# Layer 1: the ratio written back into the num bank and added to the rows from there by VectorE, and bf16 parts of the rows for every block

## The chip, the cores and the metric

The kernel runs on all 8 cores of one Trainium2 chip, each with its own part of the data and no talk between them. A core has five engines that run their own instruction lists and wait for each other by semaphores: TensorE (PE, with its weight loads shown apart as PEld), VectorE (DVE), ScalarE (ACT), GpSimd (POOL) and SyncE (SP), which issues the DMAs. The metric is the device time in microseconds of the slowest core. Before the change three timed runs gave 992.38, 993.0 and 995.12 us, median 993.0.

## The reference

The input x has the shape (2, 256, 256, 384). Two layers run one after the other, each `x = x + conv(gn(x))`. gn normalises each of 32 groups of 12 channels over all pixels. conv is, with box sums padded by zeros:

```python
s = box_sum(v, axis=2, w=5)                      # over 5 pixels of a row
num = box_sum(s * s, axis=3, w=20)               # over 20 channels
d = box_sum(box_sum(v * v, axis=2, w=5), axis=3, w=20)
return nan_to_num(num / (d * norm), nan=1.0)     # norm: how many pixels the 5-box held
```

## The kernel before, in words

A core takes a slab of 132 neighbouring channels of one image (layer 0 uses them to make 120 channels, layer 1 makes 108 from these). It cuts the 256 image rows into 16 tiles and each tile into 4 blocks of 4 rows, so a layer has 64 blocks (`NBLOCK`); blocks are numbered q = 0 to 63 in layer 0 and 64 to 127 in layer 1. First all tiles are read and the group statistics are taken (to about 120 us), then layer 0 runs over its 64 blocks (to about 568 us), while VectorE also takes the statistics of what it has made, and after a short turn layer 1 runs (from about 582 us).

A block goes through four sums on TensorE. `squares_summed` sums the squares of the centred rows over pixels into `t_ps`, and in the same step turns pixels and channels. `rows_summed` does the same with the rows into `s_ps`. `den_summed` sums three bf16 parts of the turned squares (top, mid, low) over channels into `den_ps`. `num_summed` sums the squared row sums over channels into `num_ps`. The order on TensorE, for block q, is: squares of q+1, den of q, rows of q+1, num of q.

The other engines stand between these sums. ScalarE takes `top` from t_ps (L460), 1/den by a logarithm and an exponential (L509, L515), the squares of the rows (L450) and `sT` from s_ps (L468). VectorE cuts `mid` from t_ps (L843), improves 1/den in two instructions (`approach` L799, which writes back into den_ps, and `refine` L808), and `weigh` (L821) multiplies it with num_ps; the ratio then stands in SBUF, in one of three buffers (`recip`, in the trace "shared"). GpSimd cuts `low` from `mid` (L387) and `add_ratio` (L379) adds the ratio to the rows in place. SyncE stores a finished tile when `rows_out` has counted its blocks.

The rows sum goes one of two ways. Most blocks take the f32 rows as they are: 8 matmuls in f32. Blocks for which `in_thirds(q)` holds take the rows as three bf16 parts, 24 matmuls: the upper half of each f32 word, `rows_mid` (`cut_rows_mid`, L361: the rows less that half) and `rows_low` (`cut_rows_low`, L369: rows_mid less its own upper half), both cut by GpSimd into two buffers each. `in_thirds` is true in both layers for odd blocks from the eleventh of the layer on.

The order on every engine is that of the program, written out by loops over q. GpSimd's loop for block q is: low of q+1, rows_low of q+2, add of q, rows_mid of q+3. TensorE's `num_summed(q)` waits until block q-1 was weighed, `den_summed(q)` until q-1 was refined and `low` is there, `rows_summed(q)` for rows_low.

Of the kernel before, what the change touches and what calls it, by code (L numbers as in the profile page):

```python
# [66 lines left out]
def similarity_layers_kernel(nc, x, bands_w, bands_c, shares, out):  # L67
# [28 lines left out]
    with ExitStack() as ctx:  # L96
# [92 lines left out]
        def place(q):  # L189

            visit, e = divmod(q, BLOCKS)
            return q // NBLOCK, tiles[tile_of(visit) % SLOTS][:, e * BSEG:(e + 1) * BSEG, :]
# [56 lines left out]
        def in_thirds(q):  # L249

            if q < NBLOCK:
                return q % 2 == 1 and q >= CENTRED_VISITS * BLOCKS + 2
            return q % 2 == 1 and q >= NBLOCK + CENTRED_VISITS * BLOCKS + 2

        def thirds_until(q):
            return sum(in_thirds(p) for p in range(q + 1))
# [26 lines left out]
        with nc.Block() as block:  # L283
# [51 lines left out]
            def _(pool):  # L335
# [34 lines left out]
                                            ).then_inc(rows_low_cut, 1)  # L370

                def add_ratio(q):
                    layer, rows = place(q)
                    n = OUT[layer]
                    ratio = out_view(recip[q % RECIPS], layer).rearrange("p (s c) -> p s c", c=n)
                    for part in pieces(q, LAST):
                        segs = slice(part.start * PSEG, part.stop * PSEG)
                        pool.wait_ge(weighed, q + (part.stop if q in LAST else 1))
                        nc.gpsimd.tensor_tensor(rows[:, segs, 0:n], rows[:, segs, 0:n], ratio[:, segs, :],  # L379
                                                ALU.subtract).then_inc(rows_out, 1)  # L380

                def cut_low(q):
                    n = IN[q // NBLOCK]
# [7 lines left out]
                for layer in range(LAYERS):  # L391
                    start, end = layer * NBLOCK, (layer + 1) * NBLOCK
                    centre(start)
                    centre(start + 1)
                    cut_low(start)
                    centre(start + 2)
                    for q in range(start, end):
                        if q + 1 < end:
                            cut_low(q + 1)
                        if q + 3 < start + CENTRED_VISITS * BLOCKS:  # L400
                            centre(q + 3)
                        if q + 2 < end and in_thirds(q + 2):
                            cut_rows_low(q + 2)
                        add_ratio(q)
                        if q + 3 < end and in_thirds(q + 3):
                            cut_rows_mid(q + 3)

            @block.scalar
            def _(act):
# [140 lines left out]
            def _(pe):  # L550
# [123 lines left out]
                def num_summed(q):  # L674
# [3 lines left out]
                    pe.wait_ge(s_taken, q + 1)  # L678
                    if q == 0:
                        pe.wait_ge(extra_taken, 3)  # L680
                    else:
                        pe.wait_ge(weighed, q)
                    for b in range(2):
                        for s in range(PSEG):
                            pixels = slice(b * BANK + s * P, b * BANK + (s + 1) * P)
# [21 lines left out]
            def _(dve):  # L707
# [101 lines left out]
                                                       ).then_inc(refined, 1)  # L809

                def weigh(q):
                    layer = q // NBLOCK
                    if layer == 0:
                        dve.wait_ge(num_whole, q + 1)
                    else:
                        dve.wait_ge(num_done, q + 1)
                    for part in pieces(q, LAST):
                        sums, over = (v[:, part, :] for v in (both_banks(num_ps, layer),
                                                              out_halves(recip[q % RECIPS], layer)))
                        dve.wait_ge(refined, q + (part.stop if q in LAST else 1))  # L820
                        nc.vector.scalar_tensor_tensor(over, sums, TINY, over, ALU.add, ALU.mult  # L821
                                                       ).then_inc(weighed, 1)

                def whole_den(q):
                    dve.wait_ge(den_done, 2 * q + 2)
# [56 lines left out]
                for layer in range(LAYERS):  # L882
# [9 lines left out]
                    for q in range(start, end):  # L892
# [8 lines left out]
                        refine(q)  # L901
                        if layer == 0:
                            whole_num(q)
                        weigh(q)
                        if layer == 0:
                            measure_share(visit, e, True)
                            k = q - BLOCKS * (EARLY[1] + 1)
# [66 lines left out]
```

## Time and profile before

| | before |
|---|---|
| timed runs, us | 992.38, 993.0, 995.12 |
| profiled execution, us | 995.14 |
| its span on the slowest core, us | 993.3 (cores from 989.3) |
| PE busy, us | 853.0 (86%), 9698 matmuls |
| PEld busy, us | 834.2 (84%) |
| VectorE busy, us | 783.4 (79%) |
| ScalarE busy, us | 732.4 (74%) |
| GpSimd busy, us | 739.1 (74%) |
| the chain that ended last | PE 83%, DMA 10%, VectorE 4% |

The shares are means over stages of different kinds: in the first 100 us TensorE has nothing to do but wait for the data. The rows further down are therefore read by stretch. In a row that goes by time, the number at its start is microseconds from the start of the span, the second is how long the instruction or the group of equal instructions took, and a bracket at its end says how long the engine had been idle before, and who ended that. Matmuls are pipelined, so that rows of PE overlap; the starts of weight loads (PEld) show best when TensorE goes on to the next sum. "L379" is line 379 of the kernel before.

### The profile page before, as it was taken

Reading aid. Unit: us, or ns where it says so; the run is one execution under the profiler, and the core shown is the slowest. Engines: PE = TensorE matmul, PEld = TensorE weight load, DVE = VectorE, ACT = ScalarE, POOL = GpSimd, SP = SyncE. Lnnn points to the kernel's source line nnn. Section 1 sums busy time; section 2 is a strip of 40 time slices with the busy share of each in tenths; the row PEclk is TensorE's granted clock in tenths of the full one; section 3 lists DMA queues with packets and bytes.
Section 4 is the critical chain, followed back from the end, with each engine's and each line's share of the span. In section 5 each row is a group of like instructions: output and inputs, shape, how many; then the busy total and the mean of one; then the engine's idle time right before and its main releaser. Section 6 shows DMA issues by size and latency. Waiting matters only on the chain.

```text
span 993.3 us, 23465 instructions; the slowest of 8 cores (989.3 to 993.3 us)
## 1 busy us (share of the span) xinstructions
PE 853.0 (86%) x9698; PEld 834.2 (84%) x9698; DVE 783.4 (79%) x1084; ACT 732.4 (74%) x1247; POOL 739.1 (74%) x390
## 2 busy tenths in 40 slices
PE   0000499999999999999999889999999999999997
PEld 0000289999999999999999779999999999999996
DVE  4778868988989988988999966676677777777776
ACT  0000089888888888888886369888888889888874
POOL 0000178788988888898888579688888899888887
PEclk9999999999999999999999899999999999999999
DMA  9999402344444555200000002444444444211224
GB/s 277 331 332 333 150 2 88 111 142 154 150 159 165 176 176 175 89 2 1 2 2 2 1 1 89 176 171 170 165 165 166 175 165 166 86 81 78 89 89 175
DMA packets 9897, 129.80 MB, mean 131 GB/s; under 512 B 1216, under 2 KB 1472, under 8 KB 2240
## 3 DMA queue, kind: packets, MB, share of 16 engines
q1 hardware_dynamic: 9792, 128.31, 35.8%
q8 instruction: 77, 1.26, 0.5%
q14 instruction: 28, 0.23, 0.1%
HBM read 74.24 MB, written 54.07 MB: 129 GB/s over the span
## 4 chain that ended last, share of the span: by engine, by line
PE 83%; DMA 10%; DVE 4%; issue 1%; SPq 1%; ACT 1%; POOL 0%; POOLq 0%; DVEq 0%; ACTq 0%
PE num_ps L686 23%; PE t_ps L613 22%; PE s_ps L649 21%; PE den_ps L669 15%; DMA tile<-x_dram 6%; DMA band_c<-bands_c_dram 4%; DVE stats L723 1%; PE t_ps L566 1%; PE num_ps L559 1%; SPq L300 1%; DVE mid L843 0%; DVE den_ps L799 0%; DVE shared L808 0%; PE den_ps L597 0%; DVE extra_scale L745 0%
## 5 line engine op out<-in xcount | busy, mean ns | idle before, releaser
L379 POOL TENSOR_TENSOR tile<-tile,shared 128x960 f32<-128x960 f32 (+1 forms) x129 | 272.6, 2114 | 111.3 <-DVE shared L821 111.3
L387 POOL TENSOR_TENSOR low<-mid 128x1024 bf16<-128x1024 f32 (+3 forms) x131 | 242.9, 1855 | 13.9 <-DVE mid L843 13.9
L686 PE MATMUL num_ps<-band_c,sT 128*128 128x120 f32 (+1 forms) x2048 | 252.4, 277 | 0.0
L613 PE MATMUL t_ps<-band_w,square 128*128 128x130 f32 (+1 forms) x2048 | 250.8, 275 | 1.7 <-DVE mid L843 1.6
L686 PEld LDWEIGHTS num_ps<-band_c,sT 128*128 128x128 f32 (+1 forms) x2048 | 240.1, 193 | 0.1
L613 PEld LDWEIGHTS t_ps<-band_w,square 128*128 128x128 f32 (+1 forms) x2048 | 237.6, 187 | 2.8 <-DVE mid L843 1.8
L843 DVE SCALAR_TENSOR_TENSOR mid<-t_ps,rvar_col,top 128x1024 f32<-128x1024 f32 (+3 forms) x131 | 164.7, 1259 | 82.6 <-ACT top L460 82.3
L460 ACT ACTIVATE top<-t_ps,rvar_col 128x512 bf16<-128x512 f32 (+1 forms) x256 | 174.7, 687 | 64.6 <-PE t_ps L613 50.3
L723 DVE BATCH_NORM_STATS2 stats<-tile 128x6 f32<-128x384 f32 (+3 forms) x357 | 166.7, 522 | 27.5 <-DMA tile<-x_dram 27.5
L799 DVE SCALAR_TENSOR_TENSOR den_ps<-den_ps,shared 128x960 f32<-128x960 f32 (+1 forms) x129 | 143.0, 1109 | 52.0 <-ACT shared L515 50.8
L509 ACT ACTIVATE shared<-den_ps 128x480 f32<-128x480 f32 (+1 forms) x254 | 131.6, 550 | 55.1 <-DVE den_ps L828 55.1
L669 PE MATMUL den_ps<-band_b,top 128*128 128x120 bf16 (+1 forms) x1024 | 162.8, 214 | 4.4 <-DVE shared L808 4.0
L669 PE MATMUL den_ps<-band_b,low 128*128 128x120 bf16 (+1 forms) x1024 | 162.7, 214 | 0.0
L669 PE MATMUL den_ps<-band_b,mid 128*128 128x120 bf16 (+1 forms) x1024 | 162.6, 214 | 0.0
L450 ACT ACTIVATE square<-tile,mean_row 128x384 f32<-128x384 f32 (+1 forms) x294 | 158.5, 602 | 0.0
L468 ACT ACTIVATE sT<-s_ps,less_col,rstd_col 128x1024 f32<-128x1024 f32 (+1 forms) x128 | 153.0, 1195 | 0.8 <-PE s_ps L649 0.8
L821 DVE SCALAR_TENSOR_TENSOR shared<-num_ps,shared 128x960 f32<-128x960 f32 (+1 forms) x129 | 141.9, 1100 | 8.8
L649 PE MATMUL s_ps<-band_w,tile 128*128 128x130 f32 (+1 forms) x1184 | 148.0, 277 | 0.0
L808 DVE SCALAR_TENSOR_TENSOR shared<-den_ps,shared 128x960 f32<-128x960 f32 (+1 forms) x129 | 141.8, 1100 | 4.3
L649 PEld LDWEIGHTS s_ps<-band_w,tile 128*128 128x128 f32 (+1 forms) x1184 | 137.1, 187 | 0.0
L515 ACT ACTIVATE shared<-shared 128x480 f32<-128x480 f32 (+1 forms) x254 | 133.7, 580 | 0.0
L348 POOL TENSOR_TENSOR square<-tile,mean_row 128x1024 f32<-128x1024 f32 (+3 forms) x18 | 37.0, 2064 | 126.3 <-DVE mean_row L759 126.3
(69 smaller groups left out, 966.2 us busy)
## 6 DMA issues: line engine op xcount, KB each, us to landing
tile<-x_dram SPq DMA_DIRECT2D x24, 2112.0 KB, 28.0
out_dram<-tile SPq DMA_DIRECT2D x15, 2112.0 KB, 7.1
first_layer_out<-tile SPq DMA_DIRECT2D x9, 2112.0 KB, 14.5
tile<-first_layer_out SPq DMA_DIRECT2D x9, 2112.0 KB, 8.7
tile<-x_dram SPq DMA_DIRECT2D x2, 1056.0 KB, 39.3
out_dram<-tile SPq DMA_DIRECT2D x3, 528.0 KB, 2.7
out_dram<-tile SPq DMA_DIRECT2D x2, 264.0 KB, 2.1
band_w<-bands_w_dram SPq DMA_DIRECT2D x1, 512.0 KB, 38.9
```

Of the source, the lines that this page charges most:

```text
L379: nc.gpsimd.tensor_tensor(rows[:, segs, 0:n], rows[:, segs, 0:n], ratio[:, segs, :], ALU.subtract).then_inc(rows_out, 1)
L387: nc.gpsimd.tensor_tensor(low[q % 2][0:n, bank], mid[q % 2][0:n, bank], top_half(mid[q % 2][0:n, :])[:, bank], ALU.subtract).then_inc(low_ ...
L450: nc.scalar.activation(square[visit % 2][:, :, c], rows[:, :, c], ACT.Square, scale=-1.0, bias=mean_row[:, CG * k:CG * k + 1]).then_inc(ti ...
L460: nc.scalar.activation(top[q % 2][0:n, bank], t_ps[0:n, bank], ACT.Copy, scale=rvar_col[0:n, :]).then_inc(t_taken, 1)
L468: nc.scalar.activation(sT[q % 2][0:n, :], s_ps[0:n, :], ACT.Square, bias=less_col[0:n, :], scale=rstd_col[0:n, :]).then_inc(s_taken, 1)
L613: last = nc.tensor.matmul(t_ps[0:n, into:into + WN], square[visit % 2][:, e * BSEG + (2 * b + r) * HALVES + j, 0:n], band_w[:, 1, j, at:at ...
L649: last = nc.tensor.matmul(s_ps[0:height, into:into + WN], part, band, start=(r == 0 and j == 0 and i == 0), stop=(r == 1 and j == HALVES - ...
L669: last = nc.tensor.matmul(den_ps[:, b * BANK + s * m:b * BANK + (s + 1) * m], part, band_b[0:n, at:at + m], start=(s == 0 and i == 0), sto ...
L686: last = nc.tensor.matmul(num_ps[:, b * BANK + s * m:b * BANK + (s + 1) * m], sT[q % 2][0:n, pixels], band_c[0:n, at:at + m], start=(s == ...
L723: last = nc.vector.bn_stats(stats[:, k, column * 6:(column + 1) * 6], tile[:, :, CG * k:CG * (k + 1)])
L799: nc.vector.scalar_tensor_tensor(sums, sums, TINY, guess, ALU.add, ALU.mult).then_inc(near_done, 1)
L843: nc.vector.scalar_tensor_tensor(mid[q % 2][0:n, bank], t_ps[0:n, bank], rvar_col[0:n, :], top[q % 2][0:n, bank], ALU.mult, ALU.subtract). ...
```

## The change

In layer 1 GpSimd no longer adds the ratio to the rows. `weigh_in_psum` multiplies num_ps with 1/den and writes the ratio back into num_ps, and a new VectorE instruction, `add_from_psum`, adds it to the rows from there. TensorE's `num_summed` therefore waits in layer 1 for `rows_out` (the add) and no longer for `weighed`. In layer 1 `in_thirds` now holds for every block from the eleventh on, even ones too. In layer 0 `add_ratio` stays with GpSimd, but the loop has the rows_mid cut ahead of it.

```diff
@@ -250,7 +250,7 @@
 
             if q < NBLOCK:
                 return q % 2 == 1 and q >= CENTRED_VISITS * BLOCKS + 2
-            return q % 2 == 1 and q >= NBLOCK + CENTRED_VISITS * BLOCKS + 2
+            return q >= NBLOCK + CENTRED_VISITS * BLOCKS + 2
 
         def thirds_until(q):
             return sum(in_thirds(p) for p in range(q + 1))
@@ -370,14 +370,10 @@
                                             ).then_inc(rows_low_cut, 1)
 
                 def add_ratio(q):
-                    layer, rows = place(q)
-                    n = OUT[layer]
-                    ratio = out_view(recip[q % RECIPS], layer).rearrange("p (s c) -> p s c", c=n)
-                    for part in pieces(q, LAST):
-                        segs = slice(part.start * PSEG, part.stop * PSEG)
-                        pool.wait_ge(weighed, q + (part.stop if q in LAST else 1))
-                        nc.gpsimd.tensor_tensor(rows[:, segs, 0:n], rows[:, segs, 0:n], ratio[:, segs, :],
-                                                ALU.subtract).then_inc(rows_out, 1)
+                    rows = place(q)[1][:, :, 0:OUT[0]]
+                    ratio = out_view(recip[q % RECIPS], 0).rearrange("p (s c) -> p s c", c=OUT[0])
+                    pool.wait_ge(weighed, q + 1)
+                    nc.gpsimd.tensor_tensor(rows, rows, ratio, ALU.subtract).then_inc(rows_out, 1)
 
                 def cut_low(q):
                     n = IN[q // NBLOCK]
@@ -401,9 +397,10 @@
                             centre(q + 3)
                         if q + 2 < end and in_thirds(q + 2):
                             cut_rows_low(q + 2)
-                        add_ratio(q)
                         if q + 3 < end and in_thirds(q + 3):
                             cut_rows_mid(q + 3)
+                        if layer == 0:
+                            add_ratio(q)
 
             @block.scalar
             def _(act):
@@ -678,8 +675,10 @@
                     pe.wait_ge(s_taken, q + 1)
                     if q == 0:
                         pe.wait_ge(extra_taken, 3)
+                    elif layer == 0:
+                        pe.wait_ge(weighed, q)
                     else:
-                        pe.wait_ge(weighed, q)
+                        pe.wait_ge(rows_out, q)
                     for b in range(2):
                         for s in range(PSEG):
                             pixels = slice(b * BANK + s * P, b * BANK + (s + 1) * P)
@@ -809,17 +808,26 @@
                                                        ).then_inc(refined, 1)
 
                 def weigh(q):
-                    layer = q // NBLOCK
-                    if layer == 0:
-                        dve.wait_ge(num_whole, q + 1)
-                    else:
-                        dve.wait_ge(num_done, q + 1)
-                    for part in pieces(q, LAST):
-                        sums, over = (v[:, part, :] for v in (both_banks(num_ps, layer),
-                                                              out_halves(recip[q % RECIPS], layer)))
-                        dve.wait_ge(refined, q + (part.stop if q in LAST else 1))
-                        nc.vector.scalar_tensor_tensor(over, sums, TINY, over, ALU.add, ALU.mult
-                                                       ).then_inc(weighed, 1)
+                    over = out_halves(recip[q % RECIPS], 0)
+                    dve.wait_ge(num_whole, q + 1)
+                    dve.wait_ge(refined, q + 1)
+                    nc.vector.scalar_tensor_tensor(over, both_banks(num_ps, 0), TINY, over, ALU.add, ALU.mult
+                                                   ).then_inc(weighed, 1)
+
+                def weigh_in_psum(q, part):
+
+                    sums = both_banks(num_ps, 1)[:, part, :]
+                    dve.wait_ge(num_done, q + 1)
+                    dve.wait_ge(refined, q + (part.stop if q in LAST else 1))
+                    nc.vector.scalar_tensor_tensor(sums, sums, TINY, out_halves(recip[q % RECIPS], 1)[:, part, :],
+                                                   ALU.add, ALU.mult).then_inc(weighed, 1)
+
+                def add_from_psum(q, part):
+
+                    rows = place(q)[1].rearrange("p (b s) c -> p b s c", b=2)[:, part, :, 0:OUT[1]]
+                    ratio = both_banks(num_ps, 1).rearrange("p b (s c) -> p b s c", c=OUT[1])[:, part, :, :]
+                    dve.wait_ge(weighed, q + (part.stop if q in LAST else 1))
+                    nc.vector.tensor_tensor(rows, rows, ratio, ALU.subtract).then_inc(rows_out, 1)
 
                 def whole_den(q):
                     dve.wait_ge(den_done, 2 * q + 2)
@@ -901,7 +909,12 @@
                         refine(q)
                         if layer == 0:
                             whole_num(q)
-                        weigh(q)
+                        if layer == 0:
+                            weigh(q)
+                        else:
+                            for part in pieces(q, LAST):
+                                weigh_in_psum(q, part)
+                                add_from_psum(q, part)
                         if layer == 0:
                             measure_share(visit, e, True)
                             k = q - BLOCKS * (EARLY[1] + 1)
```

GpSimd in the steady part of layer 0, blocks of tile 4 and 3, before (tile<-tile,shared is the add, low the cut for den_ps, rows_mid and rows_low the parts of the rows; digits number the buffers):

```order
L387 TENSOR_TENSOR low1<-mid1 128x1024 [waits mid_cut]
L379 TENSOR_TENSOR tile4<-tile4,shared 128x8x120 [waits weighed]
L361 TENSOR_TENSOR rows_mid1<-tile3 128x1024 [waits s_summed]
L387 TENSOR_TENSOR low0<-mid0 128x1024 [waits mid_cut]
L369 TENSOR_TENSOR rows_low1<-rows_mid1 128x1024 [waits rows_mid_cut]
L379 TENSOR_TENSOR tile4<-tile4,shared 128x8x120 [waits weighed]
L387 TENSOR_TENSOR low1<-mid1 128x1024 [waits mid_cut]
```

and after:

```order
L383 TENSOR_TENSOR low1<-mid1 128x1024 [waits mid_cut]
L361 TENSOR_TENSOR rows_mid1<-tile3 128x1024 [waits s_summed]
L376 TENSOR_TENSOR tile4<-tile4,shared 128x8x120 [waits weighed]
L383 TENSOR_TENSOR low0<-mid0 128x1024 [waits mid_cut]
L369 TENSOR_TENSOR rows_low1<-rows_mid1 128x1024 [waits rows_mid_cut]
L376 TENSOR_TENSOR tile4<-tile4,shared 128x8x120 [waits weighed]
L383 TENSOR_TENSOR low1<-mid1 128x1024 [waits mid_cut]
```

The rows_mid cut has gone past one add, which waits for weighed; the rest has its old order.

GpSimd in the steady part of layer 1 before, one odd and one even block:

```order
L387 TENSOR_TENSOR low1<-mid1 120x1024 [waits mid_cut]
L379 TENSOR_TENSOR tile6<-tile6,shared 128x8x108 [waits weighed]
L361 TENSOR_TENSOR rows_mid1<-tile6 128x8x120 [waits s_summed]
L387 TENSOR_TENSOR low0<-mid0 120x1024 [waits mid_cut]
L369 TENSOR_TENSOR rows_low1<-rows_mid1 128x8x120 [waits rows_mid_cut]
L379 TENSOR_TENSOR tile6<-tile6,shared 128x8x108 [waits weighed]
```

and after:

```order
L383 TENSOR_TENSOR low1<-mid1 120x1024 [waits mid_cut]
L369 TENSOR_TENSOR rows_low1<-rows_mid1 128x8x120 [waits rows_mid_cut]
L361 TENSOR_TENSOR rows_mid0<-tile0 128x8x120 [waits s_summed,tile_landed0]
L383 TENSOR_TENSOR low0<-mid0 120x1024 [waits mid_cut]
L369 TENSOR_TENSOR rows_low0<-rows_mid0 128x8x120 [waits rows_mid_cut]
L361 TENSOR_TENSOR rows_mid1<-tile0 128x8x120 [waits s_summed,tile_landed0]
```

The adds are gone, and each block has a low, a rows_low and a rows_mid.

VectorE in the steady part of layer 1 before (num_ps with shared is the weighing):

```order
L799 SCALAR_TENSOR_TENSOR den_ps<-den_ps,shared 128x2x432 [waits recip_done]
L808 SCALAR_TENSOR_TENSOR shared<-den_ps,shared 128x864 [waits near_done]
L821 SCALAR_TENSOR_TENSOR shared<-num_ps,shared 128x864 [waits refined,num_done]
L843 SCALAR_TENSOR_TENSOR mid0<-t_ps,rvar_col,top0 120x1024 [waits t_taken,den_done]
L799 SCALAR_TENSOR_TENSOR den_ps<-den_ps,shared 128x2x432 [waits recip_done]
L808 SCALAR_TENSOR_TENSOR shared<-den_ps,shared 128x864 [waits near_done]
```

and after:

```order
L798 SCALAR_TENSOR_TENSOR den_ps<-den_ps,shared 128x2x432 [waits recip_done]
L807 SCALAR_TENSOR_TENSOR shared<-den_ps,shared 128x864 [waits near_done]
L822 SCALAR_TENSOR_TENSOR num_ps<-num_ps,shared 128x2x432 [waits refined,num_done]
L830 TENSOR_TENSOR tile5<-tile5,num_ps 128x8x108 [waits weighed]
L851 SCALAR_TENSOR_TENSOR mid1<-t_ps,rvar_col,top1 120x1024 [waits t_taken,den_done]
L798 SCALAR_TENSOR_TENSOR den_ps<-den_ps,shared 128x2x432 [waits recip_done]
L807 SCALAR_TENSOR_TENSOR shared<-den_ps,shared 128x864 [waits near_done]
```

A block has one instruction more, the add behind the weighing and ahead of the next mid, and the weighing's output is num_ps.

## Rows read from the trace of the kernel before

**Rows 1.** By stretches: us, busy (count) per engine, PEclk, DMA share, GB/s:

```profile
300.00:350.00 50.00, 48.45 (x566) 47.70 (x565) 45.51 (x66) 41.90 (x72) 43.65 (x23) 1.00 0.46 161
700.00:750.00 50.00, 50.00 (x605) 49.88 (x604) 35.27 (x32) 44.52 (x76) 44.17 (x25) 1.00 0.43 171
```

**Rows 2.** Layer 0, weight loads by time: start us, us, operation, [idle before]:

```profile
305.43 1.87 PEld L613 LDWEIGHTS t_ps<-band_w,square 128*128 128x128 f32 x16
307.33 0.10 PEld L669 LDWEIGHTS den_ps<-band_b,top 128*128 128x128 bf16 x1
...
309.14 0.10 PEld L649 LDWEIGHTS s_ps<-band_wb,tile 128*128 128x128 bf16 x1 [0.53 <-issue]
...
318.94 1.87 PEld L613 LDWEIGHTS t_ps<-band_w,square 128*128 128x128 f32 x16
```

**Rows 3.** List of waits, whole span: us in total, times, longest us:

```profile
PEld s_ps L649 <- issue: 14.2, 27, 0.5
```

**Rows 4.** Layer 0, GpSimd by time, same columns as rows 2:

```profile
301.30 2.22 POOL L379 TENSOR_TENSOR tile<-tile,shared 128x960 f32<-128x960 f32 x1 [1.69 <-DVE shared L821]
303.48 1.89 POOL L361 TENSOR_TENSOR rows_mid<-tile 128x1024 f32<-128x1024 f32 x1
305.33 1.88 POOL L387 TENSOR_TENSOR low<-mid 128x1024 bf16<-128x1024 f32 x1
307.19 1.88 POOL L369 TENSOR_TENSOR rows_low<-rows_mid 128x1024 bf16<-128x1024 f32 x1
```

**Rows 5.** Layer 0, VectorE by time:

```profile
302.20 1.28 DVE L843 SCALAR_TENSOR_TENSOR mid<-t_ps,rvar_col,top 128x1024 f32<-128x1024 f32 x1
...
308.82 0.18 DVE L828 TENSOR_TENSOR den_ps<-den_ps,extra_addden 128x16 f32<-128x16 f32 x1 [0.34 <-PE den_ps L669]
...
312.28 1.16 DVE L808 SCALAR_TENSOR_TENSOR shared<-den_ps,shared 128x960 f32<-128x960 f32 x1
...
314.64 0.55 DVE L723 BATCH_NORM_STATS2 stats<-tile 128x6 f32<-128x384 f32 x1
```

**Rows 6.** 480 to 556 us, VectorE by line and form: count, us, mean:

```profile
L731 DVE BATCH_NORM_AGGREGATE lane_mv<-stats 128x2 f32<-128x72 f32 x10 | 4.6, 463 | 0.0
```

**Rows 7.** End of layer 0, all engines by time:

```profile
550.09 1.16 DVE L821 SCALAR_TENSOR_TENSOR shared<-num_ps,shared 128x960 f32<-128x960 f32 x1
...
552.26 2.27 DVE L738 TENSOR_SCALAR stats<-lane_mv 128x11 f32<-128x11 f32 x1
552.28 2.22 POOL L379 TENSOR_TENSOR tile<-tile,shared 128x960 f32<-128x960 f32 x1
```

**Rows 8.** Layer 1, weight loads by time:

```profile
700.10 0.10 PEld L669 LDWEIGHTS den_ps<-band_b,top 120*128 120x128 bf16 x1
...
706.21 0.10 PEld L669 LDWEIGHTS den_ps<-band_b,top 120*128 120x128 bf16 x1
...
709.19 1.86 PEld L686 LDWEIGHTS num_ps<-band_c,sT 120*128 120x128 f32 x16
...
712.74 0.10 PEld L669 LDWEIGHTS den_ps<-band_b,top 120*128 120x128 bf16 x1
```

**Rows 9.** Layer 1, VectorE by time:

```profile
705.28 1.06 DVE L821 SCALAR_TENSOR_TENSOR shared<-num_ps,shared 128x864 f32<-128x864 f32 x1
707.32 1.28 DVE L843 SCALAR_TENSOR_TENSOR mid<-t_ps,rvar_col,top 120x1024 f32<-120x1024 f32 x1 [0.99 <-ACT top L460]
709.13 1.07 DVE L799 SCALAR_TENSOR_TENSOR den_ps<-den_ps,shared 128x864 f32<-128x864 f32 x1 [0.52 <-ACT shared L515]
```

**Rows 10.** Layer 1, ScalarE by time:

```profile
712.23 1.51 ACT L460 ACTIVATE top<-t_ps,rvar_col 120x512 bf16<-120x512 f32 x2 [0.52 <-PE t_ps L613]
```

**Rows 11.** Layer 1 (580 to 980 us), GpSimd by line and form:

```profile
L387 POOL TENSOR_TENSOR low<-mid 120x1024 bf16<-120x1024 f32 x62 | 117.4, 1894 | 5.1 <-DVE mid L843 5.1
...
L361 POOL TENSOR_TENSOR rows_mid<-tile 128x960 f32<-128x960 f32 x27 | 48.2, 1786 | 0.0
```

**Rows 12.** The end, GpSimd by time:

```profile
988.70 2.14 POOL L379 TENSOR_TENSOR tile<-tile,shared 128x432 f32<-128x432 f32 x2 [1.98 <-DVE shared L821]
```

## The prediction

> **What bounds the kernel now.** I read the table by stretches first [rows 1]. In both steady stretches TensorE is the engine with nothing left: its weight loads (PEld) are busy 47.70 of 50 us in layer 0 and 49.88 of 50 in layer 1, at a granted clock of 1.00. VectorE is at 45.51 and 35.27, ScalarE at 41.90 and 44.52, GpSimd at 43.65 and 44.17. So a change pays in layer 1 only if it takes work off TensorE, and in layer 0 also if it takes away what makes TensorE pause.
>
> Then the order of time on TensorE's weight loads. In layer 0 two blocks take 13.51 us (305.43 to 318.94), with a pause of 0.53 in front of the first split rows sum [rows 2]. The list of waits has this pause 27 times, 14.2 us in all, put down to "issue" [rows 3]; 27 is the number of odd blocks from 11 to 63, those whose rows are split. GpSimd names the real cause: its rows_low of that block runs from 307.19 to 309.07, and the weight load starts at 309.14 [rows 2, 4]. Before that it had sat idle for 1.69 us, waiting for VectorE's ratio, with the rows_mid cut queued behind that wait [rows 4]. A second, smaller pause hangs on the same queue: the cut "low" ends at 307.21 and den_ps starts at 307.33, 0.1 later than 305.43 + 1.87 - 0.07 (a group of 16 loads overlaps the next by 0.07 in undisturbed places) [rows 2, 4].
>
> In layer 1 no pause is left. A block whose next rows are split takes 6.11 us (700.10 to 706.21), one whose next rows go through whole in f32 takes 6.53 (706.21 to 712.74) [rows 8].
>
> **The change part by part.**
>
> *Layer 1, even blocks split too.* Blocks 74 to 126, even, are 27 blocks; each turns a 6.53 block into a 6.11 one, 0.42 us: 27 x 0.42 = 11.3 us, if nothing else needs more than 6.11. What has to fit:
> - GpSimd, per block: low 1.89 + rows_mid 1.79 + rows_low as long as rows_mid (it has as many elements) = 5.47 us [rows 11]. The add that leaves makes the room. GpSimd then waits only for mid. In the trace mid starts at 707.32 and lasts 1.28 [rows 9]; low, rows_low, rows_mid then end by 708.6 + 5.5 = 714.1, and the next mid is ready at 708.6 + 6.11 = 714.7.
> - ScalarE: 44.52 busy of 50 at a mean block of 6.32 is 5.63 per block [rows 1]; it still waits 0.52 for t_ps at its tile copy in the heavier of its two kinds of block [rows 10]. Of that the shorter rows sum takes 0.42; some 0.1 us is left.
> - VectorE gets one instruction more, 128x864 f32 from PSUM and SBUF into SBUF. Its nearest row is the one that it follows, the weighing: the same count, one input from PSUM, one from SBUF, output in SBUF, 1.06 us [rows 9]. I take 1.06. The lower bound is 0.90: 864 elements at what 96 more cost between 864 and 960 (1.06 and 1.16) [rows 7, 9]; the upper is 2.27, what a VectorE instruction lasts in the trace when it meets GpSimd [rows 7]. The weighing writes to PSUM instead of SBUF; den_ps<-den_ps does that in 1.07 [rows 9], so nothing changes there. VectorE's busy time per block, 35.27 / 50 x 6.32 = 4.46 [rows 1], becomes 5.52, with some 0.2 between dependent instructions 5.7 us, of 6.11.
> - The place of the add: it follows the weighing (705.28 to 706.34), so it ends at about 707.4. Queued behind it is mid, which starts at 707.32 today and sat idle 0.99 before, for ScalarE [rows 9]. So mid slips by about 0.1, and the next instruction, at 709.13 after a wait of 0.52 for ScalarE, hides that [rows 9].
> - The new wait: num_ps is free only after the add, not after the weighing. TensorE wants it at 709.19 [rows 8], 0.4 earlier with the shorter rows sum, 708.8; the add ends at 707.4. Cover 1.4 us. If that cover is gone, each us costs a us in 64 blocks.
>
> *Layer 0, rows_mid ahead of the add.* The cut moves into the idle 1.69 us. From the rows: rows_mid at 299.6 to 301.5, add to 303.7, low (mid is there at 302.20 + 1.28 = 303.48) to 305.6, rows_low to 307.5, instead of 309.07 [rows 4, 5]. TensorE wants it at 309.14 - 0.53 = 308.6: 1.1 us early, and low is 1.6 earlier. Both pauses go: 0.53 + 0.1 = 0.63 a pair. What is late next: the add starts 0.2 later, and it is waited for only two blocks on (the buffer of ratios) and a tile on. A pair then takes 12.88; GpSimd needs 2 x 2.22 + 4 x 1.88 = 11.96 of it [rows 4]. VectorE is the tight one: 308.82 to 314.64 + 0.55 = 6.37 a block, 12.74 a pair [rows 5]. And the loop den_ps, shared, den_ps: VectorE's refining ends at 312.28 + 1.16 = 313.44 [rows 5], where TensorE, without the pause, would come to the next den_ps at 313.5. That is cover of 0.1, so up to 0.1 a pair may stay.
>  - Blocks 11 to 51: 21 pairs x 0.63 = 13.2.
>  - Blocks 52 to 61 carry a further 0.46 on VectorE each, ten times [rows 6]: 6.37 + 0.46 = 6.83, less an overlap of 0.1, times two is 13.5, today's pair. There VectorE is the bound already: 0 to 0.4 in all, I take 0.2.
>  - One VectorE instruction of 11 elements takes 2.27 there, 552.26 to 554.53, and a GpSimd add stands from 552.28 to 554.50 [rows 7]. Its ratio was ready at 550.09 + 1.16 = 551.25 [rows 7], but it was behind rows_low. When rows_low is early, the add ends about 553.5: between 0 and 2 us, I take 0.8 (the 1.0 of the earlier end, less new overlap). It is on the path: behind it on VectorE stands all that the next den_ps waits for.
>
> *The end.* GpSimd's last two half adds, 2.14 us one behind the other [rows 12], become two VectorE half adds of about 0.6 between the weighings: 0.4 saved (0 to 1).
>
> Sum: 11.3 + 13.2 + 0.2 + 0.8 + 0.4 = 25.9 us. The profiled execution took 995.14 us (span 993.3): 969.2. It is 2.1 above the median of the timed runs, 993.0, from which the sum gives 967.1. I say 968.
>
> **Rivals.**
>
> 1. *VectorE becomes the bound of layer 1.* From an add of 1.5 us on (6.11 - 5.7 above 1.06) the 54 blocks follow VectorE; at 1.7 a block is 6.32, today's mean, and layer 1 gives nothing: 993.0 - 14.6 = 978. For it: 0.4 us of room is not much. Against: the weighing's 1.06 with the same operands [rows 9].
>
> 2. *Layer 0 gives nothing.* The pause is named "issue", not GpSimd [rows 3], and VectorE has 0.1 us of cover; if TensorE then waits for VectorE instead, only layer 1 and the end are left: 993.0 - 11.7 = 981. Against: the 0.07 us between the end of rows_low and the load, and 12.74 under 12.88 [rows 2, 4, 5].
>
> 3. *Slower: VectorE's add waits for GpSimd at the SBUF.* One row shows such a wait: 11 elements took 2.27 beside a GpSimd add [rows 7], where an instruction of 16 takes 0.18 [rows 5]. GpSimd will be busy 5.47 of 6.11 us, so nearly every new add would meet one of its instructions. With 2.27 in place of 1.06 VectorE's block is 6.9; layer 1 goes from 10 x 6.53 + 54 x 6.32 = 406.6 to 64 x 6.9 = 441.6, and the time to 993.0 + 35.0 - 14.6 = 1013. It decides from an add of about 1.95 us on (6.58 a block). Against: mid, the weighing and the den_ps instruction read or write SBUF too, and stand at 1.28, 1.06 and 1.07 beside a GpSimd that is busy 88% [rows 1, 9].
> The Trainium skill (GPSIMD Engine Reference, Key points) says that GpSimd shares its SBUF interfaces with VectorE, and that they contend where the VectorE instruction runs in a two-port mode or has two SBUF inputs. By that rule the instruction of 2.27 us, with SBUF alone as its source, would be one that waits, and the add, whose ratio comes from PSUM, would not: 968. An add that read its ratio from SBUF would be rival 3 by the rule. No row here has a two-input VectorE instruction from SBUF beside GpSimd, so this half stays unshown.
>
> **How the numbers follow.** The forecast has 0.79, rival 1 0.07, rival 2 0.08, rival 3 0.06. The forecast's own range is 964 to 973 (the 0 to 0.1 a pair, the 0 to 2 of the small instruction, the 2 us between profiled run and median). The range of 8 in 10 reaches over rivals 1 and 2: 964 to 981. A measurement of this kernel tells 0.3%, 3 us, from no change; the forecast and rivals 1 and 2 are all faster by more. Faster 0.92, same 0.02, slower 0.06.
>
> **What would show it.** Right: in layer 0 no pause of TensorE in front of rows_low's loads, pairs near 12.9, and GpSimd's rows_low ending 1 us or more before that load; in layer 1 all blocks from 74 at 6.11 to 6.15, VectorE's add at 1.06, its wait for ScalarE before mid gone and the one after mid still there. Wrong: pauses of TensorE ahead of num_ps with the add as releaser (rival 1), ahead of den_ps in layer 0 with VectorE as releaser (rival 2), or an add that lasts 2 us (rival 3). A granted clock under 1.00 in either stretch would upset all of it.

## The result, and the profile after

The changed kernel takes 968.74 us (median of 5 runs, 968.00 to 969.50), the kernel before, in the same series, 993.69. The ratio is 0.9747, with a 95% interval of 0.9733 to 0.9762: 25 us less. The forecast was 968. Some executions of some kernels show a lower clock on one die and a longer time; every time and ratio from here on is of the other executions.

The head of the page of the changed kernel (its slowest core is core 2; the profiled execution took 968.74 us):

```profile
span 966.8 us, 23997 instructions; the slowest of 8 cores (964.2 to 966.8 us)
...
PE 838.3 (87%) x9914; PEld 822.7 (85%) x9914; DVE 842.7 (87%) x1149; ACT 729.5 (75%) x1247; POOL 708.5 (73%) x379
```

PE is down from 853.0 to 838.3 us although it has more instructions, VectorE is up from 783.4 to 842.7, GpSimd down from 739.1 to 708.5. By stretches, the same two as [rows 1], with the same columns:

```profile
300.00:350.00 50.00, 50.00 (x595) 49.90 (x595) 46.59 (x66) 43.89 (x77) 45.77 (x24) 1.00 0.49 160
700.00:750.00 50.00, 50.00 (x652) 49.89 (x652) 44.48 (x42) 45.41 (x78) 44.16 (x25) 1.00 0.46 182
```

Weight loads now fill 49.90 of 50 us in layer 0 too, where they filled 47.70, and VectorE in layer 1 has gone from 35.27 to 44.48. The clock stays at 1.00.

Layer 0, weight loads by time, which answer to [rows 2]. The first line begins den_ps of an even block, the second the split rows sum behind it, the last the den_ps two blocks on:

```profile
300.04 0.10 PEld L666 LDWEIGHTS den_ps<-band_b,top 128*128 128x128 bf16 x1
...
301.36 0.10 PEld L646 LDWEIGHTS s_ps<-band_wb,tile 128*128 128x128 bf16 x1
...
304.50 1.87 PEld L610 LDWEIGHTS t_ps<-band_w,square 128*128 128x128 f32 x16
306.29 0.10 PEld L666 LDWEIGHTS den_ps<-band_b,top 128*128 128x128 bf16 x1
...
312.97 0.10 PEld L666 LDWEIGHTS den_ps<-band_b,top 128*128 128x128 bf16 x1
```

The pause of 0.53 is gone: from the first den_ps load to the first split load it is 1.32 us, where it was 309.14 - 307.33 = 1.81. The den_ps loads follow the squares by 1.79 instead of 1.90. The pair takes 312.97 - 300.04 = 12.93 instead of 13.51. GpSimd shows why, against [rows 4]:

```profile
298.70 1.90 POOL L369 TENSOR_TENSOR rows_low<-rows_mid 128x1024 bf16<-128x1024 f32 x1
300.93 2.23 POOL L376 TENSOR_TENSOR tile<-tile,shared 128x960 f32<-128x960 f32 x1 [0.34 <-DVE shared L814]
303.11 1.90 POOL L383 TENSOR_TENSOR low<-mid 128x1024 bf16<-128x1024 f32 x1
304.96 1.90 POOL L361 TENSOR_TENSOR rows_mid<-tile 128x1024 f32<-128x1024 f32 x1
307.59 2.23 POOL L376 TENSOR_TENSOR tile<-tile,shared 128x960 f32<-128x960 f32 x1 [0.73 <-DVE shared L814]
```

The rows_low cut that the load at 301.36 needs ended at 300.60, 0.76 us ahead of it; it used to end 0.07 ahead. rows_mid at 304.96 stands ahead of the add at 307.59, which still waits for VectorE, but with nothing behind it that TensorE is short of. VectorE in the same place, against [rows 5]:

```profile
301.61 0.18 DVE L836 TENSOR_TENSOR den_ps<-den_ps,extra_addden 128x16 f32<-128x16 f32 x1 [0.29 <-PE den_ps L666]
...
305.07 1.16 DVE L807 SCALAR_TENSOR_TENSOR shared<-den_ps,shared 128x960 f32<-128x960 f32 x1
...
306.35 1.16 DVE L814 SCALAR_TENSOR_TENSOR shared<-num_ps,shared 128x960 f32<-128x960 f32 x1
...
307.89 0.17 DVE L836 TENSOR_TENSOR den_ps<-den_ps,extra_addden 128x16 f32<-128x16 f32 x1
```

The block of [rows 5], whose den_ps stands ahead of a split rows sum, has 0.29 us of idle time left (at 301.61), where it had 0.34; the other block of the pair has none any more (at 307.89). The refining ends at 306.23, and TensorE's den_ps at 306.29 did not wait. So the cover of 0.1 us was just enough.

Layer 1 of the changed kernel by time, against [rows 8, 9]. First the weight loads (the first of den_ps in two blocks, and the first of num_ps):

```profile
701.26 0.10 PEld L666 LDWEIGHTS den_ps<-band_b,top 120*128 120x128 bf16 x1
...
707.38 0.10 PEld L666 LDWEIGHTS den_ps<-band_b,top 120*128 120x128 bf16 x1
...
709.94 1.86 PEld L685 LDWEIGHTS num_ps<-band_c,sT 120*128 120x128 f32 x16
```

VectorE there, by time (weighing, add, mid, refining):

```profile
700.33 1.07 DVE L822 SCALAR_TENSOR_TENSOR num_ps<-num_ps,shared 128x864 f32<-128x864 f32 x1
701.43 1.05 DVE L830 TENSOR_TENSOR tile<-tile,num_ps 128x864 f32<-128x864 f32 x1
702.40 1.28 DVE L851 SCALAR_TENSOR_TENSOR mid<-t_ps,rvar_col,top 120x1024 f32<-120x1024 f32 x1
704.18 1.07 DVE L798 SCALAR_TENSOR_TENSOR den_ps<-den_ps,shared 128x864 f32<-128x864 f32 x1 [0.50 <-ACT shared L512]
```

One line of GpSimd there:

```profile
703.76 1.90 POOL L383 TENSOR_TENSOR low<-mid 120x1024 bf16<-120x1024 f32 x1 [0.73 <-DVE mid L851]
```

A block takes 6.12 us, even or odd. The add lasts 1.05, the wait of 0.99 for ScalarE ahead of mid is gone, the one of 0.50 behind it is left. num_ps starts at 709.94, 1.35 us after the end of the add that it waits for, the next one after the one shown (707.54 + 1.05 = 708.59). GpSimd waits 0.73 for mid in every block.

Where the time went, from the start of the first den_ps load of each block on core 0 of both kernels (one core, so that the parts add up; n to m means from block n's den_ps to block m's):

| blocks | before, us | after, us | change | forecast |
|---|---|---|---|---|
| start to 0 | 132.32 | 130.78 | -1.5 | none |
| 0 to 10 | 66.93 | 66.69 | -0.2 | (next line) |
| 10 to 52, layer 0 in pairs | 283.76 | 271.51 | -12.3 | -13.2 |
| 52 to 62, with the early statistics | 67.57 | 66.05 | -1.5 | -0.2 |
| 62 to 63, the small instructions | 8.66 | 8.35 | -0.3 | -0.8 |
| 63 to 64, the turn | 24.91 | 24.92 | 0.0 | 0 |
| 64 to 74 | 65.29 | 64.87 | -0.4 | (next line) |
| 74 to 126, all split | 328.94 | 318.07 | -10.9 | -11.3 |
| 126 to the end | 14.96 | 14.56 | -0.4 | -0.4 |

The first line is the loading of the input, which differs by that much from run to run and core to core. The other lines come to 26.0 us.

### The profile page after: what moved, and what is told of

Its sections match the earlier page's. It is cut to its first block, busy times and chain, and to the rows that moved or that the text cites. A ratio compares the mean times of both kernels' runs of the same rounds, so it can differ in the third digit from the quotient of the medians.

```text
span 966.8 us, 23997 instructions; the slowest of 8 cores (964.2 to 966.8 us)
## 1 busy us (share of the span) xinstructions
PE 838.3 (87%) x9914; PEld 822.7 (85%) x9914; DVE 842.7 (87%) x1149; ACT 729.5 (75%) x1247; POOL 708.5 (73%) x379
## 4 chain that ended last, share of the span: by engine, by line
PE 77%; DVE 10%; DMA 10%; ACT 1%; issue 1%; SPq 1%; ACTq 0%; DVEq 0%
PE t_ps L610 22%; PE num_ps L685 21%; PE s_ps L646 18%; PE den_ps L666 15%; DMA tile<-x_dram 6%; DMA band_c<-bands_c_dram 4%; DVE stats L722 3%; DVE den_ps L798 2%; DVE shared L807 2%; DVE shared L814 1%; DVE mid L851 1%; PE num_ps L556 1%; ACT shared L506 1%; SPq L300 1%; DVE lane_mv L730 0%
## 5 line engine op out<-in xcount | busy, mean ns | idle before, releaser
L376 POOL TENSOR_TENSOR tile<-tile,shared 128x960 f32<-128x960 f32 x64 | 142.8, 2231 | 46.7 <-DVE shared L814 46.7
L851 DVE SCALAR_TENSOR_TENSOR mid<-t_ps,rvar_col,top 128x1024 f32<-128x1024 f32 (+3 forms) x131 | 164.0, 1254 | 11.1 <-ACT top L457 10.9
L361 POOL TENSOR_TENSOR rows_mid<-tile 128x960 f32<-128x960 f32 (+1 forms) x81 | 148.0, 1827 | 0.0
L369 POOL TENSOR_TENSOR rows_low<-rows_mid 128x960 bf16<-128x960 f32 (+1 forms) x81 | 147.9, 1825 | 0.0
L646 PE MATMUL s_ps<-band_wb,tile 128*128 128x130 bf16 x648 | 114.6, 220 | 0.0
```

The costliest lines, as they stand in the source:

```text
L646: last = nc.tensor.matmul(s_ps[0:height, into:into + WN], part, band, start=(r == 0 and j == 0 and i == 0), stop=(r == 1 and j == HALVES - ...
L851: nc.vector.scalar_tensor_tensor(mid[q % 2][0:n, bank], t_ps[0:n, bank], rvar_col[0:n, :], top[q % 2][0:n, bank], ALU.mult, ALU.subtract). ...
```

## Experiments

Two theories stand against the one of the prediction (a TensorE that sets both layers, freed by two unrelated edits): that GpSimd was simply too loaded, so that the order is of no account, and that the faster engine for the add is itself the gain. The first four runs take the change apart.

**The order in layer 0 alone.** The kernel before with

```diff
+                        if layer == 0 and q + 3 < end and in_thirds(q + 3):
+                            cut_rows_mid(q + 3)
                         add_ratio(q)
-                        if q + 3 < end and in_thirds(q + 3):
+                        if layer == 1 and q + 3 < end and in_thirds(q + 3):
                             cut_rows_mid(q + 3)
```

> The kernel before with one edit: in layer 0 GpSimd cuts rows_mid ahead of its add; layer 1 is as before. My theory (TensorE's pauses in layer 0 come from rows_low, which is late because rows_mid stands behind an add that waits): pairs of 12.93 us instead of 13.51 in blocks 10 to 52, blocks 52 to 62 at 6.65 instead of 6.76, together some 13.5 to 14 us, so 980 us. Rival (the order is of no account, GpSimd was too loaded and layer 0 gained by something else): 993.7.

Measured: 979.97 us, ratio 0.9874 (0.9856 to 0.9893). Blocks 10 to 52 took 271.52 us, 52 to 62 66.05, as in the whole change, and 74 to 126 328.96, as before. The stretch of layer 0 is that of the whole change:

```profile
300.00:350.00 50.00, 50.00 (x595) 49.90 (x595) 46.55 (x67) 43.91 (x77) 45.80 (x24) 1.00 0.49 161
```

GpSimd does the same work as before here, no add has left it, and yet TensorE's pauses are gone. So it was the order. By the ratio the gain is 12.5 us, a good 1 us less than I had written.

**Layer 1 alone.** The changed kernel with the old order in layer 0:

```diff
-                        if q + 3 < end and in_thirds(q + 3):
-                            cut_rows_mid(q + 3)
                         if layer == 0:
                             add_ratio(q)
+                        if q + 3 < end and in_thirds(q + 3):
+                            cut_rows_mid(q + 3)
```

> The changed kernel with layer 0 put back into its old order (add ahead of the rows_mid cut). My theory: layer 0 has pairs of 13.51 and its pauses of 0.53 again, layer 1 keeps 6.12 per block from block 74 on; 27 x 0.42 = 11.3 and some 0.4 at the end are left of the gain, so 982 us, and the gains of this kernel and of the swap alone add up to that of the whole change, 25 us. Rival (the order gives nothing): 968.7.

Measured: 981.74 us, ratio 0.9894 (0.9874 to 0.9914). Blocks 10 to 52 are back at 283.87 and 74 to 126 stay at 318.07. In the list of waits the line of [rows 3] is back:

```profile
PEld s_ps L646 <- issue: 14.2, 27, 0.5
```

The two ratios multiply to 0.9769, against 0.9747 for the whole, within the three intervals; by stages the gains of the two runs add up to that of the whole change within a tenth of a microsecond.

**The add on VectorE, but no further split.** The changed kernel with the old order in layer 0 and

```diff
-            return q >= NBLOCK + CENTRED_VISITS * BLOCKS + 2
+            return q % 2 == 1 and q >= NBLOCK + CENTRED_VISITS * BLOCKS + 2
```

> The kernel before with one edit: in layer 1 the ratio stays in the num bank and VectorE adds it to the rows; only odd blocks are split, and layer 0 has its old order. My theory (TensorE sets layer 1, so a faster add gives nothing by itself): blocks of 6.53 and 6.11 in turn as before, 0.4 at the end, 993.3 us. Rival (the add on the faster engine is itself the gain): some 982.

Measured: 991.53 us, ratio 0.9991 (0.9978 to 1.0003): no difference. Its stretch of layer 1:

```profile
700.00:750.00 50.00, 50.00 (x603) 49.90 (x600) 43.28 (x41) 44.48 (x76) 29.10 (x16) 1.00 0.45 171
```

GpSimd falls from 44.17 to 29.10 of 50 us and the time does not move, since TensorE stays at 49.90. The add on the faster engine is no gain; it is the room for one.

**The split for every block, but the add left on GpSimd.** The kernel before with the opposite edit of the same line.

> The kernel before with one edit: in layer 1 even blocks are split too from block 74 on, and GpSimd keeps its add. My theory: GpSimd then has 1.89 + 1.79 + 1.79 + 2.03 = 7.5 us per block (7.3 with the overlap of neighbours) and sets layer 1: 54 x (7.3 to 7.5 - 6.32) = 53 to 64 us more, 1047 to 1058. Rival (the split is the gain wherever the add stands): 982.

Measured: 1045.38 us, one run. Blocks 74 to 126 take 7.33 us each. Its stretch of layer 1, columns as in [rows 1]:

```profile
700.00:750.00 50.00, 44.09 (x544) 41.99 (x541) 30.83 (x28) 39.17 (x66) 50.00 (x28) 1.00 0.38 143
```

Two lines of its list of waits, 700 to 950 us (columns as in [rows 3]):

```profile
PEld s_ps L649 <- issue: 20.5, 34, 0.8
PEld den_ps L669 <- issue: 20.0, 34, 0.7
```

GpSimd is busy for 50.00 of 50 us, and TensorE waits for its two cuts. Less work for TensorE made the kernel 5% slower. So neither half of the change in layer 1 is worth anything without the other.

**Does the place of the ratio matter?** The changed kernel, weighing into SBUF as before, the add reading from there:

```diff
-                    nc.vector.scalar_tensor_tensor(sums, sums, TINY, out_halves(recip[q % RECIPS], 1)[:, part, :],
-                                                   ALU.add, ALU.mult).then_inc(weighed, 1)
+                    over = out_halves(recip[q % RECIPS], 1)[:, part, :]
+                    nc.vector.scalar_tensor_tensor(over, sums, TINY, over, ALU.add, ALU.mult).then_inc(weighed, 1)
...
-                    ratio = both_banks(num_ps, 1).rearrange("p b (s c) -> p b s c", c=OUT[1])[:, part, :, :]
+                    ratio = out_halves(recip[q % RECIPS], 1).rearrange("p b (s c) -> p b s c", c=OUT[1])[:, part, :, :]
```

> The changed kernel with one edit: in layer 1 the weighing writes the ratio to SBUF as it did before, and VectorE's add takes it from there, so that the add has two inputs from SBUF. Theory of rival 3 with the rule of the Trainium skill's GPSIMD Engine Reference (contention where a VectorE instruction has two SBUF inputs): the add's row lasts visibly longer than 1.06 us because it waits for GpSimd instructions of 1.8; if it waits out a whole one VectorE's block is 6.9 or more and the time 1000 to 1015. Rival (f32 adds do not wait, whatever their inputs): rows of 1.06 and 968.7, and the writing back into the num bank was of no account.

Measured: 972.30 us, ratio 0.9786 (0.9766 to 0.9806). Neither theory gave this time. By line and form, 650 to 950 us (count, busy us, mean ns, idle us ahead), of this kernel:

```profile
L361 POOL TENSOR_TENSOR rows_mid<-tile 128x960 f32<-128x960 f32 x49 | 127.3, 2598 | 0.0
...
L830 DVE TENSOR_TENSOR tile<-tile,shared 128x864 f32<-128x864 f32 x49 | 83.3, 1701 | 1.7
```

Two of these lines in the changed kernel, the same stretch:

```profile
L361 POOL TENSOR_TENSOR rows_mid<-tile 128x960 f32<-128x960 f32 x49 | 87.7, 1791 | 0.0
...
L830 DVE TENSOR_TENSOR tile<-tile,num_ps 128x864 f32<-128x864 f32 x49 | 51.6, 1053 | 1.7
```

The add lasts 1.70 instead of 1.05 us, and rows_mid 2.60 instead of 1.79; GpSimd's other two instructions keep their 1.89 and 1.78. By time, from this kernel: the one block in which the add began just behind rows_mid, and a block of the steady stretch:

```profile
626.68 1.79 POOL L361 TENSOR_TENSOR rows_mid<-tile 128x960 f32<-128x960 f32 x1
626.89 2.50 DVE L830 TENSOR_TENSOR tile<-tile,shared 128x864 f32<-128x864 f32 x1
...
706.40 1.78 POOL L369 TENSOR_TENSOR rows_low<-rows_mid 128x960 bf16<-128x960 f32 x1
...
707.39 1.70 DVE L830 TENSOR_TENSOR tile<-tile,shared 128x864 f32<-128x864 f32 x1
...
708.14 2.60 POOL L361 TENSOR_TENSOR rows_mid<-tile 128x960 f32<-128x960 f32 x1
```

Both adds end a little over 0.9 us behind the end of the GpSimd instruction that was under way when they began (628.47 and 629.39; 708.18 and 709.09), although one had 1.58 us of it ahead and the other 0.79. On all eight cores every add of this run that began with 0.2 us or more of a GpSimd instruction to go ends 0.91 to 0.92 behind it. So the add stands still until that instruction is done. In the steady stretch rows_mid starts in the meantime and stands still in its turn, until the add is done: it ends 1.65 us behind the add (710.74 and 709.09). In the changed kernel the add begins beside rows_mid too (707.54, rows_mid at 707.36) and lasts 1.05.

So two SBUF inputs do contend with GpSimd here. That is what the Trainium skill (GPSIMD Engine Reference, Key points) says of them.

GpSimd then has 1.89 + 2.60 + 1.78 = 6.27 us a block, less overlaps, and VectorE its 5.51 (the next two runs) and 0.65 more, 6.16. Blocks 74 to 126 take 6.16 each; neither engine waits for another there, and which of them sets the pace is not shown. Writing back into the num bank is worth 2.0 us in these blocks and 3.6 between the medians, not 45.

**How much room VectorE has.** The changed kernel with one, then two, instructions behind the add in layer 1 whose result nothing reads:

```diff
+                            for k in range(1):      # 2 in the second run
+                                nc.vector.bn_stats(stats[:, k, 0:6], band_w[:, 0, :, 0:192])
```

> The changed kernel with one VectorE instruction more per block of layer 1, behind the add: a statistic over 384 elements of a constant that nothing reads, 0.47 us. After the change VectorE idles 0.50 per block, for ScalarE, ahead of its den_ps instruction. My theory (that idle time is all the room VectorE has): the instruction fits in, 968.7, at most 970. If the room is the 0.4 of the prediction: 54 x 0.07 = 4 us more, 972.5. Rival (VectorE sets layer 1 already): 54 x 0.47 = 25 more, 994.

> The same with two such instructions, 0.94 us. My theory: 0.94 - 0.50 = 0.44 per block shows, 54 x 0.44 = 24, 992; blocks of 6.55 with TensorE waiting for VectorE. The ten whole blocks ahead have 0.4 more room and show nothing. Rival (VectorE has wide room): 968.7. Rival (VectorE sets layer 1 already): 1019.

Measured: 968.28 us with one (ratio 0.9749, 0.9728 to 0.9769), 986.34 with two (0.9929, 0.9908 to 0.9950). The stretch of layer 1 with one, columns as in [rows 1]:

```profile
700.00:750.00 50.00, 50.00 (x656) 49.87 (x655) 48.22 (x50) 45.75 (x78) 44.14 (x26) 1.00 0.47 182
```

The same stretch with two:

```profile
700.00:750.00 50.00, 48.86 (x621) 47.85 (x619) 48.65 (x55) 43.43 (x74) 41.56 (x24) 1.00 0.45 175
```

Two lines of the list of waits with two, 650 to 950 us:

```profile
POOL low L383 <- DVE mid L851: 49.6, 47, 1.1
...
PEld s_ps L646 <- issue: 12.2, 38, 0.5
```

One is free. Two cost 17.6 us, not 24: blocks of 6.42 on average, 6.44 in most. VectorE itself waits for nobody in that list. Its own block is then 6.44 less the 0.93 that the two take from start to start, 5.51 us, and its room was 6.12 - 5.51 = 0.61, not the 0.50 of the idle time: the den_ps instruction, when it no longer waits, also starts 0.08 before the end of mid. The price does not come as a wait of TensorE for VectorE: GpSimd's low waits for mid, rows_low is late behind it, and TensorE pauses ahead of the rows sum ("issue", again rows_low).

**The small instructions at the end of layer 0.** In the changed kernel this stands there, by time, GpSimd and VectorE:

```profile
535.50 2.22 POOL L376 TENSOR_TENSOR tile<-tile,shared 128x960 f32<-128x960 f32 x1 [0.71 <-DVE shared L814]
...
536.32 1.43 DVE L736 COPY stats<-lane_mv 128x11 f32<-128x11 f32 x1
```

The copy of 11 elements lasts 1.43 us, until 0.03 us after the end of the GpSimd add (537.75 and 537.72). In the kernel before, two of the eight cores (0 and 4) had the 2.27 of [rows 7], which ends as close behind the add (554.53 and 554.50). On the other six the same instruction lasted 0.16, and blocks 62 to 63 took 6.55 or 6.56. This is it on core 1 of the kernel before:

```profile
550.85 0.16 DVE L738 TENSOR_SCALAR stats<-lane_mv 128x11 f32<-128x11 f32 x1
```

In the changed kernel all eight have the 1.43. The edit puts the instructions between refining and weighing of block 62:

```diff
                         refine(q)
+                        if q == BLOCKS * (EARLY[1] + 1) + GROUPS - 1:
+                            dve.wait_ge(dve_chain, links[0])
+                            join_up(1)      # memset, copy and scaling, taken out of join_early
```

> The changed kernel with one edit: the two small VectorE instructions on 11 elements that close the early statistics of layer 1 stand one block later in the program, between refining and weighing of block 62, when GpSimd is idle. In the changed kernel the copy lasts 1.43 us on all 8 cores, beside a GpSimd add. My theory (it waits for GpSimd, and den_ps of block 63 waits for it): the copy lasts 0.2, TensorE's wait ahead of that den_ps falls from 3.9 by 1.3 to 1.7, 967.1. Rival (the wait for den_ps has another cause): 968.7.

Measured: 966.13 us (965.65 to 966.71), ratio 0.9724 (0.9704 to 0.9745).

VectorE of this kernel by time, where the small instructions now stand:

```profile
539.39 1.16 DVE L815 SCALAR_TENSOR_TENSOR shared<-den_ps,shared 128x960 f32<-128x960 f32 x1
540.48 0.16 DVE L744 COPY stats<-lane_mv 128x11 f32<-128x11 f32 x1
```

And one line of its list of waits, 530 to 550 us:

```profile
PEld den_ps L666 <- DVE shared L815: 2.2, 1, 2.2
```

The copy lasts 0.16; TensorE's wait is 2.2 us instead of 3.9, blocks 62 to 63 take 6.64 instead of 8.35, and the turn behind them 24.20 instead of 24.92. That is 2.4 us, near the 2.6 between the medians; I had written 1.6. Why the turn is shorter too is not shown.

**A version that beats both.** The same, and the split in layer 1 from block 72 on; beside it the changed kernel once more.

```diff
-            return q >= NBLOCK + CENTRED_VISITS * BLOCKS + 2
+            return q >= NBLOCK + CENTRED_VISITS * BLOCKS
```

> The changed kernel with two edits: the two small VectorE instructions one block later, as in the run before, and the split of rows in layer 1 from block 72 on instead of 74, where GpSimd has no centring left. My theory: two more blocks at 6.12 instead of 6.53, 0.8 us, beside the 2.4 that the later instructions gave: 965.4. Rival (GpSimd is late with the parts of blocks 72 and 73, as it comes from the centring): 966.1 or more, with a pause of TensorE ahead of those row sums.

> The changed kernel itself once more, beside the former, so that the two stand on the same chip: 968.7 and a ratio of 0.9747 to the kernel before; the former is then 3.3 us shorter than this one. Rival (what the small instructions gave was the chip's doing): both within 1 us.

Measured: 965.15 us, ratio 0.9717 (0.9697 to 0.9736), beside 968.72 and 0.9754 (0.9737 to 0.9771). The median of this version is 3.6 us lower, and its slowest run (965.91) is shorter than the shortest of the changed kernel (968.63). Blocks 72 to 74 take 12.23 instead of 12.64 us from den_ps to den_ps, with no pause of TensorE.

## Why the prediction was right, and where it was off

- *TensorE bounds both layers.* Shown: taking the add from GpSimd alone moves nothing, taking pauses or matmul work from TensorE does.
- *The pause named "issue" is rows_low.* Shown by the swap alone. Its size was off by a little: I added 0.53 and 0.1 and got 0.63 a pair; it is 0.58. The 0.53 of idle time ahead of the load holds 0.04 of the ordinary passage from den_ps to the split rows sum (1.32 us without a pause, I had reckoned 1.81 - 0.53 = 1.28). Over 21 pairs that is the 1 us between 13.2 and 12.3. The cover was mis-sized too: rows_low ends 0.76 us ahead of the load, where 1.1 was reckoned and a sign of being right was 1 or more. The add, which stands ahead of low and rows_low and waits for VectorE, starts 1.30 us behind TensorE's den_ps (306.29 and 307.59), where the reckoning had it at 0.96 (300.54 in the trace before, and 301.5).
- *Blocks 52 to 61.* Mis-sized: 1.5 us instead of 0.2. I took VectorE to be the bound there at 13.5 a pair, with an overlap of 0.1. Undelayed it needs 6.60 to 6.65 a block, as more of the instructions overlap. TensorE does wait for it now, 0.3 to 0.4 at a time; a line of the changed kernel's list of waits, 480 to 545 us:

```profile
PEld den_ps L666 <- DVE shared L807: 5.3, 5, 3.9
```

  (Five waits, the long one of which is the next point.)
- *The small instruction.* This step failed. I read 0.8 us of gain from one core. The mechanism was right (it waits for GpSimd), but core 0 was one of two cores that met it, by 0.02 us (552.26 against 552.28 in [rows 7]); on the other six it began as closely ahead of the add, by 0.01 to 0.02, and went through in 0.16. The earlier add did not take the meeting away; it made it certain on all cores, on the copy ahead of the scaling. The slowest core gained 0.3, six cores lost 1.8, and the later place shows that some 2.4 us were to be had.
- *27 blocks of 0.42.* Right: 10.9 + 0.4 = 11.3.
- *The add at 1.06, hidden.* Right: 1.05. The reckoning of VectorE's block was too high, 5.7 instead of 5.51, and with it the point of rival 1: an add of about 1.66 us, not 1.5.
- *The wait of num_ps for the add.* Right: in the steady stretch TensorE never waits for it, with 1.35 us in hand where 1.4 was reckoned.
- *The end.* Right: 0.4. The two half adds and the two half weighings alternate and the last add ends at 964.1:

```profile
961.69 0.61 DVE L822 SCALAR_TENSOR_TENSOR num_ps<-num_ps,shared 128x432 f32<-128x432 f32 x1
...
963.50 0.60 DVE L830 TENSOR_TENSOR tile<-tile,num_ps 128x432 f32<-128x432 f32 x1
```

- *Rival 3* had its mechanism in the chip but not in this kernel: with the ratio in SBUF the add does stand still for GpSimd. Its price was wrong by far, 3.6 us instead of 45. I let every add lose 1.21 us (2.27 - 1.06), as if it always met a GpSimd instruction near its start; in the steady stretch it meets the last 0.79 of rows_low and loses 0.65, and VectorE had 0.61 us of room for that.

The errors of the terms (-0.9, +1.3, -0.5, in us of gain over the forecast) cancel for the most part. That the total is closer than its parts is luck.

## What to carry to other kernels

Moving work from a loaded engine to a faster one is worth nothing while a third engine sets the pace; it is worth what the freed engine can then do for that third one, and only the pair of edits shows it. On an engine that works in program order, look for work that waits for nobody behind an instruction that waits: moving it ahead was half of this gain and cost no work at all. And before pricing a rare stall from one core's trace, look at the same row on the other cores.

## What was not expected of the hardware

Two things. VectorE's add with two SBUF inputs waits until the GpSimd instruction under way is done, and GpSimd's rows_mid behind that waits for the add (the add takes 1.70 or 2.50 us instead of 1.05, rows_mid 2.60 instead of 1.79). The small copy and scaling between SBUF operands wait in the same way (1.43 and 2.27 us for 11 elements that take 0.16 alone).

And the slowest core of the changed kernel, core 2, loses its time at the start of layer 1, where TensorE's granted clock is lower: it takes 26.11 us from block 63 to 64, core 0 24.92. The stretch from 562 to 570 us on core 0 (columns as in [rows 1]):

```profile
562.00:570.00 8.00, 5.89 (x61) 5.49 (x62) 2.78 (x8) 6.67 (x11) 7.33 (x5) 1.00 0.00 1
```

The same stretch on core 2:

```profile
562.00:570.00 8.00, 6.36 (x49) 5.95 (x49) 1.89 (x6) 5.43 (x8) 6.59 (x5) 0.79 0.00 1
```

One group of 16 weight loads took 3.06 us on core 2 instead of 1.84, which is the lower of the clock's two levels, 1.2 against 2.4 GHz, for a part of it, after TensorE had waited 1.84 us for mid. Core 0 waited as long and kept its clock. On five cores of the kernel before (1, 2, 3, 5 and 6) the clock is 0.79 from 572 to 580 us, at the first squares of layer 1; on the other three it is 1.00. What decides it no run here tells, nor whether the change has a part in it.
